# Evicting the output tiles of the second product: from one fused VectorE instruction to ScalarE, GpSimd and a second ScalarE pass

## The diff under test

The fused VectorE instruction that evicted each half of `ps_o` (scale, add the residual that lay in `o_t`, sum) is gone. ScalarE scales each half into `o_t`, in its own program order behind the tap, SiLU and cast of that step; GpSimd adds the residual from a new buffer `r_t`; ScalarE then makes two passes over the whole tile, one for the sum and one for the sum of squares, and normalizes one step later than it did. The residual is loaded into `r_t` once the add of two tiles earlier is done, and the first ones once the whole ladder is done. On TensorE the transposes of the ladder stand behind the first product of their step instead of ahead of it, and the one of the quantized values is one step later (`QT_PLACE`).

```diff
     NEARLY, NMID, NLATE = 4, 12, 2
     LV, LA, LG = 7, 5, 11
-    QT_PLACE = 12
-    OC = 7
+    QT_PLACE = 13
+    OC = 6
...
@@ -517,8 +520,8 @@
     def sp_residual(sp, tn):
 
         if tn >= 2:
-            sp.wait_ge(out_st[tn % 2], 16 * (tn // 2))
-        sp.dma_start(out=o_t[tn % 2][:], in_=r1_hbm[tn * 128 + 2:tn * 128 + 130, :]
+            sp.wait_ge(o_add, tn - 1)
+        sp.dma_start(out=r_t[tn % 2][:], in_=r1_hbm[tn * 128 + 2:tn * 128 + 130, :]
                      ).then_inc(r1g_ld[tn % 2], 16)
...
             if g2 == 0:
-
-                sp.wait_ge(lad_v, LV * (NT - 1) + 5)
-                sp.wait_ge(r1_st, 16 * (NT - 1))
+                wait_ladder(sp)
                 sp_residual(sp, 0)
-                sp.wait_ge(lad_a, LA * NT)
-                sp.wait_ge(r1_st, 16 * NT)
                 sp_residual(sp, 1)
...
         for i in range(M2_STEP + NP * NG + 1):
             L, p = divmod(i, NP)
             q, u = L - 1, i - M2_STEP
-            if i < LADDER_STEPS and tile_piece(NSLOT + i, 0) is not None:
-                pe_transposes(pe, tile_piece(NSLOT + i, 0))
-            if i < LADDER_STEPS and tile_piece(NSLOT + i, QT_PLACE) is not None:
-                pe_qt(pe, tile_piece(NSLOT + i, QT_PLACE))
             if p == MXP + 1 and 0 <= q < NG:
                 pe.wait_ge(mx_v, 3 * q + 2)
                 if q >= 1:
@@ -828,6 +823,10 @@
                 mm.then_inc(s2_bc, 1)
             if L < NG:
                 pe_m1(pe, L, p)
+            if i < LADDER_STEPS and tile_piece(NSLOT + i, 0) is not None:
+                pe_transposes(pe, tile_piece(NSLOT + i, 0))
+            if i < LADDER_STEPS and tile_piece(NSLOT + i, QT_PLACE) is not None:
+                pe_qt(pe, tile_piece(NSLOT + i, QT_PLACE))
             if 0 <= u - 1 < NP * NG:
                 pe_m2(pe, u - 1, 1)
             if 0 <= u < NP * NG:
...
-    def dve_o_half(v, tn, nh):
-        g, si = divmod(tn, 2)
-        s_ = slice(nh * 512, (nh + 1) * 512)
-        v.wait_ge(m2_mm, 2 * tn + nh + 1)
-        if nh == 0:
-            v.wait_ge(r1g_ld[tn % 2], 16 * (tn // 2 + 1))
-            if tn >= 2:
-                v.wait_ge(o_nrm, tn - 1)
-        v.scalar_tensor_tensor(o_t[tn % 2][:, s_], ps_o[:, s_], acol[g % 2][:, 6 + si:7 + si],
-                               o_t[tn % 2][:, s_], OP.mult, OP.add,
-                               accum_out=tcl[tn % 2][:, nh:nh + 1]).then_inc(o_ev, 1)
...
                 dve_max(v, *divmod(i - 2, NP))
-
-            for nh in range(2):
-                tn, r = divmod(i - M2_STEP - nh - 7, 8)
-                if r == 0 and 0 <= tn < 2 * NG:
-                    dve_o_half(v, tn, nh)
...
-    def act_o_square(a, tn):
-        a.wait_ge(o_ev, 2 * tn + 2)
+    def act_o_scale(a, tn, nh):
+
+        g, si = divmod(tn, 2)
+        s_ = slice(nh * 512, (nh + 1) * 512)
+        a.wait_ge(m2_mm, 2 * tn + nh + 1)
+        if nh == 0:
+            a.wait_ge(mx_v, 3 * g + 3)
+            if tn >= 2:
+                a.wait_ge(out_st[tn % 2], 16 * (tn // 2))
+        a.activation(o_t[tn % 2][:, s_], ps_o[:, s_], AF.Copy,
+                     scale=acol[g % 2][:, 6 + si:7 + si]).then_inc(o_ev, 1)
+
+    def act_o_sums(a, tn):
+        a.wait_ge(o_add, tn + 1)
         if tn >= 1:
             a.wait_ge(o_sq, tn)
+        a.activation(sq_t[:], o_t[tn % 2][:], AF.Copy, accum_out=tcl[tn % 2][:, 0:1]
+                     ).then_inc(o_sum, 1)
+        a.wait_ge(o_sum, tn + 1)
         a.activation(sq_t[:], o_t[tn % 2][:], AF.Square, accum_out=tcl[tn % 2][:, 2:3]
                      ).then_inc(o_sq, 1)
 
@@ -1491,13 +1488,6 @@
                 act_silu(a, i - 1)
             if p in QUANT_AT and 0 <= q < NG:
                 act_cast(a, q, QUANT_AT[p])
-
-            tn, r = divmod(i - M2_STEP - 9, 8)
-            if r == 0 and 0 <= tn < 2 * NG:
-                act_o_square(a, tn)
-            tn, r = divmod(i - M2_STEP - 10, 8)
-            if r == 0 and 0 <= tn < 2 * NG:
-                act_o_norm(a, tn)
             if p == DQP + 1 and L + 1 < NG:
                 act_dq(a, L + 1)
             if i < LADDER_STEPS:
@@ -1505,6 +1495,17 @@
             if i == LADDER_STEPS:
 
                 wait_ladder(a)
+
+            for nh in range(2):
+                tn, r = divmod(i - M2_STEP - nh - 7, 8)
+                if r == 0 and 0 <= tn < 2 * NG:
+                    act_o_scale(a, tn, nh)
+            tn, r = divmod(i - M2_STEP - 10, 8)
+            if r == 0 and 0 <= tn < 2 * NG:
+                act_o_sums(a, tn)
+            tn, r = divmod(i - M2_STEP - 11, 8)
+            if r == 0 and 0 <= tn < 2 * NG:
+                act_o_norm(a, tn)
 
 
     def pool_lo_stream(gp, kind, g, h):
@@ -1587,23 +1588,25 @@
         for tn in range(2 * NG):
             c, b = tcl[tn % 2], OC * tn
             gp.wait_ge(o_ev, 2 * tn + 2)
+            gp.wait_ge(r1g_ld[tn % 2], 16 * (tn // 2 + 1))
+            gp.tensor_tensor(o_t[tn % 2][:], o_t[tn % 2][:], r_t[tn % 2][:], op=OP.add
+                             ).then_inc(o_add, 1)
             if tn >= 2:
                 gp.wait_ge(o_nrm, tn - 1)
-            gp.tensor_tensor(c[:, 3:4], c[:, 0:1], c[:, 1:2], op=OP.add).then_inc(o_col, 1)
+            gp.wait_ge(o_sum, tn + 1)
+            gp.tensor_scalar(c[:, 4:5], c[:, 0:1], -1.0 / H, None, OP.mult
+                             ).then_inc(o_col, 1)
             gp.wait_ge(o_col, b + 1)
-            gp.tensor_scalar(c[:, 4:5], c[:, 3:4], -1.0 / H, None, OP.mult
-                             ).then_inc(o_col, 1)
-            gp.wait_ge(o_col, b + 2)
             gp.tensor_tensor(c[:, 5:6], c[:, 4:5], c[:, 4:5], op=OP.mult).then_inc(o_col, 1)
             gp.wait_ge(o_sq, tn + 1)
             gp.tensor_scalar(c[:, 6:7], c[:, 2:3], 1.0 / H, EPS, OP.mult, OP.add
                              ).then_inc(o_col, 1)
-            gp.wait_ge(o_col, b + 4)
+            gp.wait_ge(o_col, b + 3)
             gp.tensor_tensor(c[:, 7:8], c[:, 6:7], c[:, 5:6], op=OP.subtract
                              ).then_inc(o_col, 1)
+            gp.wait_ge(o_col, b + 4)
+            gp.tensor_tensor(c[:, 8:9], c[:, 7:8], s_mhalf[:], op=OP.pow).then_inc(o_col, 1)
             gp.wait_ge(o_col, b + 5)
-            gp.tensor_tensor(c[:, 8:9], c[:, 7:8], s_mhalf[:], op=OP.pow).then_inc(o_col, 1)
-            gp.wait_ge(o_col, b + 6)
             gp.tensor_tensor(c[:, 9:10], c[:, 4:5], c[:, 8:9], op=OP.mult
                              ).then_inc(o_col, 1)
 
```

More of the change, by code:

```diff
@@ L54 @@
 M2_STEP = NP + M2P
-NSTEP = M2_STEP + NP * NG + 3
+NSTEP = M2_STEP + NP * NG + 4
 RQW = 384
@@ L142 @@
 NSLOT = 24 * NAG
-LADDER_STEPS = 32
+LADDER_STEPS = 33
 def tile_place(t):
@@ L300, in build_nc @@
     sq_t = at("ladder", "sq_t", [128, H], BF16)
+    r_t = [at("ladder", f"r_t{i}", [128, H]) for i in range(2)]
     ps_m1 = [psum(st_c, f"ps_m1_{i}", [128, 1024]) for i in range(2)]
@@ L380, in build_nc @@
     o_ev = sem("o_ev")
+    o_add = sem("o_add")
+    o_sum = sem("o_sum")
     o_sq = sem("o_sq")
```

## What the kernel has to compute

```python
def act_quant(x):
    scale = 127.0 / jnp.clip(jnp.max(jnp.abs(x), axis=-1, keepdims=True), 1e-05)
    return jnp.clip(jnp.round(x * scale), -128, 127) / scale
...
def _L0_ffn_ref(x, w1, conv_w, conv_b, w2):
    h = bit_linear(x, w1)            # x quantized per row, w1 ternary: 1024 -> 4096
    h = depthwise_conv1d(h.transpose(0, 2, 1), conv_w, conv_b)   # 3 taps along the sequence
    h = h.transpose(0, 2, 1)
    h = jax.nn.silu(h)
    return bit_linear(h, w2)         # h quantized per row, w2 ternary: 4096 -> 1024
...
x = _layernorm(x + _L0_attn_ref(x, ...), axis=-1)
x = _layernorm(x + _L0_ffn_ref(x, L0_ffn_w1, L0_ffn_conv_w, L0_ffn_conv_b, L0_ffn_w2), axis=-1)
```

## Baseline

| | before |
|---|---|
| median of 3 runs (lowest to highest) | 1231.49 us (1230.79 to 1231.73) |
| profiled execution, its own time | 1232.13 us |
| span of its slowest core (8 cores: 1226.1 to 1230.5) | 1230.5 us |
| TensorE matmuls busy | 1105.7 us (90%) |
| VectorE busy | 815.4 us (66%) |
| ScalarE busy | 793.2 us (64%) |
| GpSimd busy | 230.6 us (19%) |
| stage of steady steps, 850 to 1050 us: TensorE, VectorE, ScalarE busy | 189.5, 188.9, 158.9 of 200 us |

### Profiler output for the unedited kernel

How to read it: one execution, slowest core, us unless ns; L and a number is a source line. 1 busy time by engine, 2 the same in 40 slices (tenths; PEclk the granted TensorE clock), 3 DMA queues, 4 the chain that set the end, 5 groups by cost and what they waited for, 6 DMA issues and landing times.

```text
span 1230.5 us, 26330 instructions; the slowest of 8 cores (1226.1 to 1230.5 us)
## 1 busy us (share of the span) xinstructions
PE 1105.7 (90%) x8622; PEld 846.9 (69%) x8622; DVE 815.4 (66%) x1502; ACT 793.2 (64%) x1248; POOL 230.6 (19%) x375
## 2 busy tenths in 40 slices
PE   5988899999999999999998576799999999999987
PEld 4446788888888898888887354466666656566633
DVE  4227544352435658375654988789898989898960
ACT  4137528677664747657563866878787878787842
POOL 0024011121112535354440210000000000000011
PEclk9989999999999999999999887899999999999999
DMA  8568557778662867867659110111111111201011
GB/s 248 171 204 266 194 172 232 258 226 272 192 212 76 243 190 216 246 208 248 189 163 279 49 52 27 34 55 43 53 45 52 45 51 42 55 19 52 26 44 68
DMA packets 85302, 169.74 MB, mean 138 GB/s; under 512 B 31796, under 2 KB 48855, under 8 KB 85168
## 3 DMA queue, kind: packets, MB, share of 16 engines
q1 hardware_dynamic: 77520, 146.60, 39.3%
q10 hardware_dynamic: 7648, 21.47, 5.0%
HBM read 138.41 MB, written 29.64 MB: 137 GB/s over the span
## 4 chain that ended last, share of the span: by engine, by line
PE 57%; DVE 15%; issue 14%; ACT 11%; DMA 1%; ACTq 1%; DVEq 1%; POOL 1%; SPq 0%; POOLq 0%
PE ps_a L714 9%; PE ps_a L715 9%; PE ps_a L716 9%; PE ps_o L769 8%; PE ps_m L788 7%; DVE sc_a L1103 3%; DVE hpre L1122 3%; DVE rmax L1166 2%; DVE sc_a L1111 2%; PE ps_a L684 2%; PE ps_a L686 2%; PE ps_a L685 2%; ACT sc_a L1435 2%; PE ps_tr L591 1%; PE ps_tr L569 1%
## 5 line engine op out<-in xcount | busy, mean ns | idle before, releaser
L788 PE MATMUL ps_m<-r1qg,w1q 128*128 128x258 bf16 x2048 | 257.8, 282 | 20.7 <-DVE hpre L1122 20.7
L788 PEld LDWEIGHTS ps_m<-r1qg,w1q 128*128 128x128 fp8e4 x2048 | 204.1, 100 | 75.0 <-issue 25.7
L769 PE MATMUL ps_o<-w2q,hq_b 128*128 128x512 fp8e4 x1024 | 242.3, 381 | 12.1 <-DVE o_t L1183 9.6
L769 PEld LDWEIGHTS ps_o<-w2q,hq_b 128*128 128x128 bf16 x1024 | 98.7, 98 | 119.6 <-issue 25.6
L1435 ACT ACTIVATE sc_a<-hpre,s_convb,s_cw 128x256 f32<-128x256 f32 x256 | 139.0, 590 | 64.9 <-DVE hpre L1122 61.5
L714 PE MATMUL ps_a<-X_hi,Wout_hi 128*128 128x256 bf16 (+1 forms) x448 | 121.9, 272 | 3.6 <-DVE X_lo L1077 3.6
L714 PE MATMUL ps_a<-pB_h,WD_hi 128*128 128x256 bf16 (+1 forms) x448 | 122.0, 272 | 0.4 <-DVE pB_l L1070 0.4
L715 PE MATMUL ps_a<-X_lo,Win_hi 128*128 128x256 bf16 (+1 forms) x448 | 122.0, 272 | 0.0
L715 PE MATMUL ps_a<-X_lo,Wout_hi 128*128 128x256 bf16 (+1 forms) x448 | 122.0, 272 | 0.0
L715 PE MATMUL ps_a<-pB_l,WD_hi 128*128 128x256 bf16 (+1 forms) x448 | 122.0, 272 | 0.0
L714 PE MATMUL ps_a<-X_hi,Win_hi 128*128 128x256 bf16 (+1 forms) x448 | 121.9, 272 | 0.0
(11 more groups left out here) (173 smaller groups left out, 2128.7 us busy)
## 6 DMA issues: line engine op xcount, KB each, us to landing
stream<-w1t_f SPq DMA_DIRECT2D x64, 512.0 KB, 6.4
stream<-w2t_f SPq DMA_DIRECT2D x64, 512.0 KB, 4.7
stream<-xo_fm SPq DMA_DIRECT2D x16, 520.0 KB, 5.9
stream<-xq_fm SPq DMA_DIRECT2D x16, 520.0 KB, 4.7
xtm<-x_tm ACTq DMA_DIRECT2D x16, 512.0 KB
r_hbm<-ab ACTq DMA_DIRECT2D x16, 512.0 KB
o_t<-r_hbm SPq DMA_DIRECT2D x16, 512.0 KB, 3.3
out_tm<-o_t SPq DMA_DIRECT2D x16, 512.0 KB, 2.6
```

Source lines behind the costliest of these rows:

```text
L769: mm = pe.matmul(ps_o[:, nh * 512:(nh + 1) * 512], hq_b[g % 2][:, c * GW + si * 128:c * GW + si * 128 + 128], w2q[:, c * H + nh * 512:c * ...
L788: mm = pe.matmul(ps_m1[n % 2][:, i * 512:i * 512 + HW], w1q[:, c * DH + m * 128:c * DH + m * 128 + 128], r1qg[L % 2][:, c * RQW + 1:c * RQ ...
```

## Forecast, written ahead of the run

In the steady steps TensorE is busy 189.5 of 200 us and the single output buffer decides; -7.5 + 9 + 3.1 = about +4.6 us, cut to +3.5 us for freed VectorE: 1235.0 us, range 1225 to 1243 us.

## On the chip

Slower: a run takes 1.9% more time than it did.

The changed kernel took 1257.29 us (median) against 1231.61 us for the kernel before on the same chip: a ratio of 1.0193, 95% interval 1.0176 to 1.021. One of its four executions (1356.03 us) ran with four cores at a granted clock of about 0.87 instead of 0.97, and the ratio leaves such slow executions out. The kernel is slower, as forecast, but by some 24 us where 3.5 us had been predicted, and outside the range.

The account below looks back on a forecast made before the run.

Parts of the forecast that it names:

- the ladder: Start of the feed-forward stage: reordered transposes win back 4.2 and 3.3 us of two stalls, 7.5 us together.
- the steady steps: Feed-forward steps between start and last tile: later eviction of the output buffer by ScalarE adds 9 us over six tile pairs.
- the last tile: End of the kernel, bare latency: a GpSimd add (2.35 us) and a further ScalarE pass (1.06 us) add 3.1 us.
- odd tiles: Steady steps with a cast ahead of the scaling: TensorE loses about 1.7 us more on each such tile.
- even tiles: Steady steps without a cast ahead of the scaling: perhaps 0.2 us gained.
- The way to the other side: Steady steps: VectorE runs ahead, scaling costs TensorE only 0.3 us more per pair, about 1229 us; chance of faster 0.33.
- VectorE's freed time: Whole sum: relieved VectorE may shorten TensorE's other waits, a little off, from about +4.6 to +3.5 us.

## Looking back

### Why the direction was right and the size wrong

The prediction had three terms: 7.5 us gained in the ladder, 9 us lost in the steady steps, 3.1 us lost at the last tile. It came to +3.5 us; the measured difference was about +24 us (ratio 1.0193).

**Main cause.** In the changed kernel the single PSUM buffer of the second product is emptied by ScalarE, whose scaling stands in program order behind SiLU, absolute value and cast of its step, so TensorE waits for it. With the scaling moved directly behind ScalarE's convolution tap, ahead of those three, and nothing else changed, the feed-forward stage fell from 585.1 to 567.4 us (17.7 us), the ratio from 1.0193 to 1.0024, and TensorE's wait for the output buffer from 23.0 to 2.6 us (mean of the cores, up to the last broadcast of the scale). The kernel before with the reordered ladder alone needs 557.7 us for that stage, so the new eviction costs 27.4 us; this is the larger part of it.

**Ladder: right, and a little too small.** The prediction read two stalls of 4.43 and 4.40 us of VectorE, behind a TensorE that waited for the quantized values, and counted 7.5 us. With the reordered ladder alone the feed-forward stage was 9.9 us shorter, and both stalls are gone from the trace after; with the new order at the old place it was 5.2 us shorter.

**Missed: the same place in the attention stage.** The prediction took the later place, by which the quantized values are transposed one step later, to act in the feed-forward stage only, and put its cost ahead of that stage at nothing. It acts in the attention stage too, which took 663.1 us in place of 660.6 us: TensorE's waits for `X_lo` there rose from 3.6 to 10.2 us on one core, less 4.1 us of waits that went. With the order changed but the place kept, the attention stage took 658.9 us, against 664.2 us in a kernel with the later place on the same chip. That returns about half of the ladder's gain. Which instruction holds up `X_lo` was not traced further.

**Steady steps: the failed step.** The prediction had the late scaling hold up TensorE, and that was right, but it sized the whole term at 9 us; it measured 24.3 us, up to the last broadcast of the scale (534.8 us against 510.5 us with the reordered ladder alone). TensorE waited 13.5 us longer for the output buffer, the one wait that the prediction had priced. Put at nothing were 2.9 us more for casts, 2.0 us more for the scale, and 6.9 us of longer busy time for the same matmuls, at a lower granted clock; other waits were about 1 us shorter. Piece by piece:

- On odd tiles the prediction put the end of the scaling 1.7 us later than the old eviction, for the cast in front of it. The wait went from 0.42 to 2.43 us, and the scaling itself took 0.67 us where 0.6 us had been put, so this was nearly right.
- On even tiles, without a cast in front, it expected a gain of 0.2 us. TensorE waited 1.21 us for one half and 0.18 us for the other in a traced group, against 0.18 and 0.40 us before: SiLU and absolute value in front of the scaling are enough to be late. ScalarE's load was not what did it: without its second pass over the tile the waits for the output buffer stayed at 23.1 us, and the stage got only 4.9 us shorter.
- GpSimd's add was priced at the last tile only. In the steps it also holds up VectorE: a convolution tap that meets it ends only 0.28 us after the add (a pair of taps took 2.40 us instead of 0.87 us). What follows the tap comes later, SiLU and the casts behind it as well as the row maximum and the scale for the quantization; TensorE's wait for the scale grew from 2.3 to 2.8 us in a group. With the scaling ahead and the add cut to 8 of 1024 columns, the feed-forward stage fell by 12.5 us more, 10.4 us of it in the steps: 5.1 us of waits for casts, 4.0 us for the scale, and hardly any clock (0.7 us of busy time). The hold-up could be read in the trace before: there another GpSimd add of the same size, in the ladder, keeps the first of two taps from ending:

```profile
694.71 2.35 POOL L1522 TENSOR_TENSOR xtm<-xtm,s_betb 128x1024 f32<-128x1024 f32 x1
694.91 2.83 DVE L1103 SCALAR_TENSOR_TENSOR sc_a<-hpre,s_cw,sc_a 128x256 f32<-128x256 f32 x2
```

- The clock was not in the term. Between the second and the last broadcast the mean granted clock was 0.988 to 0.993 in the three kernels where VectorE evicts, and 0.978 to 0.980 in the four where ScalarE does. One group at 0.95 took 67.6 us, where one at 1.00 took 65.3 us. Neither the scaling's place nor the add nor the sum pass moved that mean; what does was not found.

So the 27.4 us of the new eviction are 17.7 us for the scaling's place and 12.5 us for the add (measured with the scaling already ahead), less 2.8 us by which the kernel without both is faster than VectorE's eviction. That last kernel leaves most of the residual out, so the 2.8 us are not a gain that could be had as it stands.

**Last tile: right.** Forecast 3.1 us, as an add and a further pass standing one behind the other; behind the last broadcast of the scale the stage took 50.3 us against 47.2 us. Leaving out the pass gave 1.3 us of it back, cutting the add 2.1 us.

**The way to the other side.** It had VectorE, freed of the evictions, running ahead, so that the scaling would cost TensorE 0.3 us per pair of tiles. This did not happen: the scaling waits for ScalarE's own earlier instructions, and VectorE was held by the add. The little that the sum took off for VectorE's freed time, 1.1 us, went the wrong way too: the waits for the scale grew by 2.0 us. With the scaling ahead and the add cut the steps were 4.5 us shorter than with VectorE's eviction, but by the output buffer, which came free sooner (waits of 2.3 us against 9.5 us); no run shows a gain from VectorE running ahead.

The profiled execution, at 1253.41 us, is the shortest of the changed kernel; some 4 us of the medians' difference (25.7 us) lie outside what its trace shows.

### What to carry to other kernels

When an eviction moves to a less busy engine, look at what stands ahead of it in that engine's program order in the very step where the buffer must come free: a single accumulator is worth a place at the head of the queue. Before moving an elementwise operation over two SBUF tensors to GpSimd, count what VectorE does at that time with two SBUF inputs: here the instruction that met the add ended only after it. A constant that sets the place of a piece of work in a shared schedule acts in every stage that uses it; price it in each. Look for the behaviour of a new instruction in the old trace: an instruction of the same kind may already stand there beside the same neighbours.

### What the runs showed of the hardware

The GpSimd add of 128x1024 fp32 (2.35 us) did not share with VectorE: a 128x256 tap with `hpre` and `sc_a` in SBUF, 0.48 us alone, took up to 2.01 us beside it and ended 0.28 us after it, while an eviction from PSUM ran beside it in its usual 0.70 us. Beside the ladder's add of that size, in the kernel before, such a tap took up to 2.43 us. The Trainium skill says on its page "SBUF — State Buffer", section "Who interferes with whom", that a VectorE instruction with two SBUF inputs contends with a GpSimd instruction that reads SBUF, and that the ports they share are an exclusive lock; the taps here agree, at 2.01 us for 0.48 us. The Trainium skill says there too that a VectorE instruction with at most one SBUF input, outside the two-port modes, does not contend with GpSimd; the eviction at 0.70 us agrees.

The clock: in the group from 1008.32 us TensorE waited 2.79 us for the scale, and the granted clock of that group was 0.95 with its first 16 matmuls at 2.99 us; in the group from 943.21 us it waited 2.82 us and the clock stayed at 1.00. The same holds between kernels: with waits of 2.3 to 2.4 us for the scale, five of six groups stayed at 1.00 on core 5 of the kernel before, and one of six with the scaling ahead and the small add. The length of that wait alone therefore does not decide it.
